# Summing the halves of three tiles of x by DMA instead of four, with ScalarE moving the quarter sums and the instruction lists redrawn

**Profiler page.** How to read it: one execution, slowest core, us unless ns; L and a number is a source line. 1 busy time by engine, 2 the same in 40 slices (tenths; PEclk the granted TensorE clock), 3 DMA queues, 4 the chain that set the end, 5 groups by cost and what they waited for, 6 DMA issues and landing times. The chain is left out here.

```text
span 801.8 us, 12223 instructions
## 1 busy us (share of the span) xinstructions
PE 642.9 (80%) x3860; PEld 528.7 (66%) x3860; DVE 531.2 (66%) x1357; ACT 337.8 (42%) x826; POOL 175.3 (22%) x244
## 2 busy tenths in 40 slices
PE   0353279696988979886989888897989799899996
PEld 0152158584967768675968677675968588688775
DVE  0865849486767876686668764795668767677312
ACT  0000317272553617272555526472555427275651
POOL 1102222222223112322232112322232112311000
PEclk9996558798896959797797959996797959799999
DMA  9996898969696969889596959888597969620011
GB/s 311 322 314 144 234 271 221 277 188 310 170 322 135 320 143 292 241 236 283 168 316 168 328 122 288 237 261 245 159 317 176 333 126 333 143 52 31 5 32 35
DMA packets 64589, 172.55 MB, mean 215 GB/s; under 512 B 4456, under 2 KB 54824, under 8 KB 58378
## 3 DMA queue, kind: packets, MB, share of 16 engines
q1 hardware_dynamic: 32512, 110.11, 37.5%
q0 software_dynamic: 27648, 49.55, 34.0%
q10 hardware_dynamic: 4362, 12.07, 4.4%
HBM read 158.99 MB, written 12.73 MB: 214 GB/s over the span
## 5 line engine op out<-in xcount | busy, mean ns | idle before, releaser
L605 PE MATMUL psO<-W,act 128*112 128x192 f32 x1344 | 283.9, 359 | 14.1 <-ACT act L729 9.1
L892 DVE TENSOR_REDUCE R<-X 128x42 f32<-128x1344 f32 (+1 forms) x112 | 235.3, 2140 | 36.6 <-DMA X<-in_x 36.3
L605 PEld LDWEIGHTS psO<-W,act 128*112 128x112 f32 x1344 | 237.2, 195 | 32.2 <-ACT act L729 14.0
L729 ACT ACTIVATE act<-psF 128x392 f32<-128x392 f32 x192 | 95.4, 497 | 188.3 <-PE psF L593 183.4
L344 POOL DMA_DIRECT2D X<-in_x x64 | 85.2, 1331 | 40.6 <-DMA X<-in_x 33.8
L593 PE MATMUL psF<-Stk,M1S 104*128 104x392 bf16 x192 | 70.6, 368 | 5.1 <-ACT act L729 4.2
L736 ACT ACTIVATE obuf<-psO 112x192 f32<-112x192 f32 x112 | 36.2, 323 | 65.0 <-PE psO L609 64.7
L544 PE MATMUL psS<-FM,UB 64*112 64x196 f32 x192 | 62.1, 503 | 0.1
L482 PE MATMUL psA<-TMR,P 49*98 49x108 f32 x64 | 14.8, 376 | 57.5 <-POOL P L360 57.5
L544 PEld LDWEIGHTS psS<-FM,UB 64*112 64x112 f32 x192 | 51.5, 279 | 10.6 <-issue 8.0
L482 PEld LDWEIGHTS psA<-TMR,P 49*98 49x98 f32 x64 | 10.8, 245 | 62.0 <-POOL P L360 54.8
(11 more groups left out here) (192 smaller groups left out, 906.1 us busy)
## 6 DMA issues: line engine op xcount, KB each, us to landing
X<-in_x SPq DMA_DIRECT2D x48, 1344.0 KB, 10.1
X<-in_x SPq DMA_DIRECT2D x64, 672.0 KB, 10.5
X<-in_x POOLq DMA_DIRECT2D x64, 672.0 KB, 9.7
out<-obuf ACTq DMA_DIRECT2D x16, 588.0 KB, 3.6
patch_sums<-R POOLq DMA_DIRECT2D x16, 147.0 KB, 6.4
Praw<-patch_sums POOLq DMA_DIRECT2D x16, 147.0 KB, 5.7
W1T<-in_w1t ACTq DMA_DIRECT2D x1, 576.0 KB
W<-in_w ACTq DMA_DIRECT2D x1, 576.0 KB
```

Of the source, the lines that this page charges most:

```text
L605: pe.matmul(to, act_sb[u % 2][:, m, i * OT:(i + 1) * OT], W2[:, m, :], start=(m == 0), stop=False)
L729: act.activation(act_sb[u % 2][:, n // 2, (n % 2) * (GT // 2):(n % 2 + 1) * (GT // 2)], psF[:, 0:GT // 2], ACT.Gelu).then_inc(act_F1.sem, 1)
L892: dve.tensor_reduce(R[:, r, t * TQ * N:(t + 1) * TQ * N].rearrange("p (q j) -> p q j", q=TQ), v, AX.XY, ALU.add).then_inc(dve_L, 1)
```

**Old kernel.**

| | before |
|---|---|
| median of 3 runs | 805.67 us |
| profiled execution, its time and its span | 803.36 us, 801.8 us |
| TensorE matmuls busy | 642.9 us (80%) |
| TensorE weight loads busy | 528.7 us (66%) |
| VectorE busy | 531.2 us (66%) |
| ScalarE busy | 337.8 us (42%) |
| GpSimd busy | 175.3 us (22%) |
| mean granted TensorE clock | 0.845 |
| plain loads, queue q1: MB, share of 16 engines | 110.11, 37.5% |
| GpSimd's queue q0: MB, share of 16 engines | 49.55, 34.0% |
| queue q10: MB, share of 16 engines | 12.07, 4.4% |

**Reference program.**

```python
def tok(x, cw):                       # (64,12,224,224) -> (64,196,192)
    pooled = x.reshape(B, C, 14, 16, 14, 16).sum(axis=(3, 5))
    return einsum('bcij,ce->bije', pooled, cw).reshape(B, 196, 192)

def attn(x):                          # x: layernorm of tok
    q, k, v = split(x @ Wqkv_w + Wqkv_b)          # 12 heads of 16
    ctx = softmax(q @ k.T / 4 + causal_mask) @ v
    sel = softmax((x @ sel_w + sel_b) / temperature)[..., 1:]
    idx = top_k(sel, 14)                          # 14 tokens of 196
    return x with (ctx @ out_w + out_b) * sel added at idx

def ffn(x):
    return gelu(x @ in_weight.T + in_bias) @ out_weight      # 192 -> 768 -> 192

h = tok(x, cw);  h = h + attn(layernorm(h));  h = h + ffn(layernorm(h))
```

**Change tried.** Tile 0, 3 and 6 of x have their second half added by DMA, in place of 0, 2, 4 and 6; the other four are loaded whole. ScalarE issues the store and the load back of the quarter sums in place of GpSimd, and the lists of GpSimd, TensorE, ScalarE and VectorE are redrawn. In a list entry the last number is the lag in periods; `A:tm` reads what `P:s` leaves, `P:s` reads what `R:ld` loads.

```diff
@@ -42,7 +42,7 @@
 TQ = 3
 XT = NQ // TQ
 NT = NG * XT
-ADDED = (0, 2, 4, 6)
+ADDED = (0, 3, 6)
 END = NG + 4
 MM = HT + 1
 NF1 = 2 * HT
@@ -383,20 +383,7 @@
                     pool.wait_ge(act_K.sem, act_K.at(g, "M"))
                     pool.tensor_tensor(d2[:, :, :], d1[:, :, :], SP[:, :, 3, :], ALU.subtract).then_inc(pool_K.sem, 1)
 
-            def step_R(g, u, name):
-                r = u % 2
-                if name == "st":
-                    pool.wait_ge(dve_L, XT * g + XT)
-                    by_itself(pool)
-                    pool.dma_start(scratch[bass.ds(g, 1)].rearrange("o p q -> (o p) q"), R[:, r, :]).then_inc(sums_out[r], 16)
-                else:
-                    pool.wait_ge(sums_out[r], landed(g, r))
-                    if exists(g - 2):
-                        pool.wait_ge(pool_P.sem, pool_P.at(g - 2, "q23"))
-                    by_itself(pool)
-                    pool.dma_start(Praw[:, r, :], sums_in[bass.ds(g, 1)].rearrange("o p q -> (o p) q")).then_inc(sums_back[r], 16)
-
-            plan = ("X:2:1 P:s:2 X:4:1 K:v:2 K:d1:2 X:6:1 K:d2:2 X:0:0 R:st:1 R:ld:1 c:s:4").split()
+            plan = ("X:3:1 K:v:2 X:6:1 K:d1:2 K:d2:2 X:0:0 c:s:4 P:s:1").split()
 
             def body(i, k):
                 for what in plan:
@@ -408,8 +395,6 @@
                         add_halves(g, int(step))
                     elif stage == "P":
                         sum_quarters(g, u % 2)
-                    elif stage == "R":
-                        step_R(g, u, step)
                     elif stage == "K":
                         stage_K(g, u, step)
                     elif u % 2:
@@ -608,10 +593,10 @@
                         pe.wait_ge(act_K.sem, act_K.at(g, "k2"))
                     pe.matmul(to, Stk2[u % 2][:, i * OT:(i + 1) * OT], RS[:, :], start=False, stop=True).then_inc(pe_F2.sem, 1)
 
-            plan = ("o:1.2:2 o:2.0:2 o:2.1:2 o:2.2:2 o:3.0:2 o:3.1:2 o:3.2:2 K:tr1:1 S:et:2 f:0:1 K:tr2:1 o:4.0:2 "
-                    "o:4.1:2 S:g:2 A:sl:1 f:1:1 o:4.2:2 f:2:1 at:0:2 f:3:1 at:1:2 at:2:2 f:4:1 o:5.0:2 f:5:1 A:st:1 "
-                    "o:5.1:2 f:6:1 G:ga:1 f:7:1 o:5.2:2 f:8:1 G:u:1 f:9:1 A:tm:0 o:6.0:2 C:xt:2 f:10:1 S:sc:1 "
-                    "o:6.1:2 C:fa:2 o:6.2:2 A:zt:0 f:11:1 C:fb:2 o:0.0:1 o:0.1:1 o:0.2:1 C:f2:2 o:1.0:1 o:1.1:1").split()
+            plan = ("f:0:1 K:tr2:1 S:g:2 A:sl:1 o:4.2:2 f:1:1 at:0:2 f:2:1 at:1:2 f:3:1 at:2:2 o:5.0:2 A:st:1 f:4:1 "
+                    "o:5.1:2 G:ga:1 f:5:1 o:5.2:2 f:6:1 G:u:1 f:7:1 o:6.0:2 f:8:1 C:xt:2 o:6.1:2 C:fa:2 S:sc:1 f:9:1 "
+                    "o:6.2:2 f:10:1 A:tm:0 f:11:1 C:fb:2 o:0.0:1 o:0.1:1 o:0.2:1 o:1.0:1 A:zt:0 o:1.1:1 o:1.2:1 "
+                    "C:f2:2 o:2.0:1 o:2.1:1 o:2.2:1 o:3.0:1 o:3.1:1 S:et:1 o:3.2:1 K:tr1:0 o:4.0:1 o:4.1:1").split()
 
             def body(i, k):
                 for what in plan:
@@ -689,6 +674,17 @@
                         act.wait_ge(pe_F2.sem, pe_F2.at(g - 2, f"o{FT - 1}"))
                     act.activation(by_tile(Stk2[u % 2]), tokens_by_tile(psA[:, :].bitcast(bf16)[0:SK, 0:GT]), ACT.Copy).then_inc(act_K.sem, 1)
 
+            def step_R(g, u, name):
+                r = u % 2
+                if name == "st":
+                    act.wait_ge(dve_L, XT * g + XT)
+                    act.dma_start(scratch[bass.ds(g, 1)].rearrange("o p q -> (o p) q"), R[:, r, :]).then_inc(sums_out[r], 16)
+                else:
+                    act.wait_ge(sums_out[r], landed(g, r))
+                    if exists(g - 2):
+                        act.wait_ge(pool_P.sem, pool_P.at(g - 2, "q23"))
+                    act.dma_start(Praw[:, r, :], sums_in[bass.ds(g, 1)].rearrange("o p q -> (o p) q")).then_inc(sums_back[r], 16)
+
             def step_G(g, u, name):
 
                 act.wait_ge(pe_G.sem, pe_G.at(g, "rs"))
@@ -739,9 +735,9 @@
                     act.dma_start(og[bass.ds(g, 1)].rearrange("o p q -> (o p) q"),
                                   obuf[u % 2][:, :, :].rearrange("p i e -> p (i e)")).then_inc(y_out[u % 2], 16)
 
-            plan = ("S:e1:2 O:0:2 S:e2:2 K:M:1 S:e3:2 S:e4:2 S:e5:2 O:1:2 K:L:1 S:n:2 K:k1:1 O:2:2 S:t:2 K:k2:1 "
-                    "f:0:1 O:3:2 f:1:1 f:2:1 f:3:1 f:4:1 f:5:1 f:6:1 O:4:2 f:7:1 O:5:2 f:8:1 G:rs:1 f:9:1 f:10:1 "
-                    "C:XH:2 C:ga:2 O:6:2 f:11:1 A:fm:0 C:gb:2 A:e:0 K:H:0 S:e0:1").split()
+            plan = ("S:n:2 K:H:1 A:fm:1 A:e:1 K:M:1 O:2:2 K:L:1 S:t:2 K:k1:1 O:3:2 K:k2:1 f:0:1 R:st:0 f:1:1 O:4:2 "
+                    "f:2:1 f:3:1 f:4:1 f:5:1 R:ld:0 f:6:1 f:7:1 C:XH:2 G:rs:1 O:5:2 C:ga:2 f:8:1 f:9:1 O:6:2 f:10:1 "
+                    "f:11:1 C:gb:2 S:e0:1 S:e1:1 S:e2:1 S:e3:1 O:0:1 S:e4:1 S:e5:1 O:1:1").split()
 
             def body(i, k):
                 for what in plan:
@@ -757,7 +753,7 @@
                     elif stage == "f":
                         step_F1(g, u, int(step))
                     else:
-                        {"A": step_A, "G": step_G, "K": step_K, "S": step_S}[stage](g, u, step)
+                        {"A": step_A, "G": step_G, "K": step_K, "R": step_R, "S": step_S}[stage](g, u, step)
 
             weights()
             periods(nc.scalar, body, 6, 2)
@@ -1075,8 +1071,8 @@
                     for m in range(3):
                         weights_heads(m)
 
-            plan = ("A:slots:2 L:0:0 G:ga:2 C:xh:3 G:u:2 A:var:1 A:log:1 A:var2:1 S:sc:2 L:1:0 L:2:0 A:sel:1 S:ri:2 "
-                    "L:3:0 L:4:0 L:5:0 L:6:0 S:g:2 A:top:1 C:os:3 S:at:2").split()
+            plan = ("S:g:3 A:top:2 S:at:3 A:slots:2 G:ga:2 C:xh:3 L:0:0 G:u:2 L:1:0 S:sc:2 A:var:1 A:log:1 A:var2:1 "
+                    "S:ri:2 L:2:0 L:3:0 L:4:0 A:sel:1 L:5:0 L:6:0 C:os:3").split()
 
             def body(i, k):
                 for what in plan:
```

**Predicted.** It took the relay from VectorE's last tile through GpSimd's store, load back and sums to TensorE as the bound. Saving 3.6 less 1.4 us a group over 14 groups gave 31 us: 775 us from 805.67, range 735 to 812.

**Effect.** The kernel now needs 9.0% less time.

The changed kernel takes 731.8 us (median of 4 runs, 729.3 to 734.3) against 804.8 us for the kernel before in the same session: a ratio of 0.9103, 95% interval 0.9041 to 0.9165. That is 73 us less, where 31 us less had been forecast.

The account below looks back on a forecast made before the run.

Parts of the forecast that it names:

- the first mechanism: Ahead of the token multiplication: other TensorE matmuls fill its wait for the quarter sums; most of 3.6 us a group goes.
- TensorE's wait for P: TensorE idle before the token multiplication until GpSimd has stored, reloaded and added quarter sums: 57.5 us in 14 waits.
- the sum: Per group: 3.6 us of wait saved less 1.4 for VectorE's whole tile, 2.2 us; over 14 groups 31 us.
- The whole tile's price: On VectorE, one tile now summed whole: 2935 instead of 1544 ns, 1.4 us more a group.
- the 1.9 us of DMA time: On the queues, half a tile less on the adding one, more on the plain one: about 1.9 us a group less.
- The clock: TensorE's granted clock falls from 1.00 to 0.50 around the wait; no gain counted, since a new gap may lower it.
- the likeliest case: Whole kernel: 775 us from 805.67, with no clock gained; faster by over 1% given 0.74.
- The floor: If the clock held, about 6 us a group less, but VectorE and queues, busy 66% and 76%, cap it near 735 us.
- The strongest way to the other side: ScalarE waits for last sum and store, delaying gelu and TensorE's first product: 3 us a group beyond savings, about 820 us.

**Why the prediction was right in direction and wrong in size.**

The direction and the first mechanism held. The prediction said that TensorE's wait for P, 57.5 us in all, would mostly go because other matmuls now stand ahead of the token multiplication; it fell to 7.7 us. The size failed: 775 us with a range of 735 to 812 was forecast, 731.8 us was measured. The prediction also did not see that VectorE's own waits would go.

**The step that failed is the sum.** It took the wait saved, 3.6 us a group, less 1.4 us for the tile that VectorE now sums whole, and stopped there. (It also multiplied by 14 a wait that it had averaged over 16 groups; 57.5 less 16 times 1.4 is 35 us and not 31, which changes little.) What sets the time is a loop that goes round once a group: VectorE's copy of the token moments, its work up to the last tile's sum, and the relay of store, load back, GpSimd's sums and TensorE's multiplication up to the next copy. The new lists take work out of its first part and let it run while the relay is under way. That part fell from 27.9 to 19.2 us, while the relay grew from 16.6 to 19.7, so a group takes 38.9 in place of 44.5 us. In these 12 groups the 8.7 us are: the softmax's start moved out (1.38 + 1.38 + 0.17, 2.9 us), one whole tile moved out (2.9), VectorE's waits for ScalarE gone (41.4 and 10.6 us in the whole span, 3.5 a group here), its waits for x in this part gone (0.6), against 1.4 for the tile summed whole: 8.5 us.

**The main cause is the two parts of the change together.** Neither does it alone. The old lists with three added tiles took 835.6 us, 30 us more than before. The new lists with four added tiles took 788.3 or 778.7 us, depending on where in GpSimd's list tile 2's adding transfer stands: 17 to 26 us less. Both together took 731.8 us, 73 us less.

**The whole tile's price had the wrong sign.** The prediction charged 1.4 us a group for it and left the 1.9 us of DMA time out of the sum. In the old lists it does cost: the part of the loop that it stands in grew by 1.7 us. In the new lists it does not: the second half of the last tile has landed 1.9 us, at the least 0.6, before VectorE reaches it. With four added tiles and the same lists VectorE got there sooner and then waited, 4.0 us a group where tile 2 was added early, so this part took 21.3 to 21.9 us and not 19.2. (The relay took 1.3 to 1.7 us more as well, which no run explains.) That half landed 11.4 to 12.3 us after its issue, and in the changed kernel 7.7. The number of adding transfers does not explain this by itself: in the old lists the same transfer took 12.0 us with three added tiles and 10.0 with four. What goes with the long landings is the plain loads beside it, 1.7 to 2.5 MB in the other kernels and 0.8 in the changed one. Why they lie elsewhere there is open: SyncE loads a tile anew as soon as VectorE has summed it, so VectorE's order places them, but no run moved them alone.

**The clock was left out of the likeliest case.** It rose from 0.845 to 0.927, and the same matmuls took 54 us less. It is not the cause by itself: with the token multiplication alone put back to its early place in the changed kernel the clock was 0.88, above the 0.845 of the kernel before, and the kernel took 844.8 us, 40 us more than that one. But it was on the loop before. At 376 to 388 us of the kernel before TensorE worked at 0.50 (1.2 GHz), after it had stood nearly idle from 370 to 376; the score matmuls took 4.26 us in place of 2.24, ScalarE got its next product at 388.1 after a wait of 8.4 us, began the exponentials at 393.4, and VectorE waited for them until 397.0.

**The floor was named near 735 us, and the kernel stands at 731.8.** The prediction gave that as the cap "if the clock held", from VectorE's and the queues' busy shares of 66% and 76% but with no working that leads to 735, so its closeness is in part luck, and made it the end of its range instead of a likely case. That VectorE becomes the limit is what the trace shows: its copy of the token moments waits under 0.1 us in 14 of 16 turns. VectorE is now busy 423.6 of the 500 us from 110 to 610 us (85%; before, 406.8 of 570, 71%).

**The strongest way to the other side did not happen.** It was that ScalarE, held by the store and the load back, would delay the gelu. ScalarE does wait for them (23.2 us for the last sum, 14.7 for the store's landing), yet with GpSimd issuing both again the kernel took 732.2 us. The Trainium skill, "DMA: Bandwidth & Descriptors", section "Issuing engine by pattern", calls the queues of the sync and scalar engines generally faster than GpSimd's. The runs here do not show it for these two transfers: the store landed in 8.6 us from ScalarE and 6.3 from GpSimd, the load back in 5.6 and 6.0, and the kernels took the same time.

What stays open: which of the list moves matter singly. The places of the token multiplication and the softmax's start alone gave 19 of the 73 us in the old lists with four added tiles (785.8 us). Nor was four added tiles with the last one's transfer issued earlier tried; it might give back the wait for it.

**What to carry to other kernels.**

Where every engine runs a list once a period, look for the loop that comes back to the same instruction one period later, and measure its parts from the timeline; a move is worth what it takes out of that loop, and work that stands in the shadow of a DMA round trip costs less than its length: here 5.9 us of VectorE's work, the softmax's start and one whole tile, moved there and made that part 3.1 us longer. A price taken in one order ("1.4 us for a tile summed whole") does not carry over to another: here it was +30 us in the old lists and -47 to -57 in the new ones. When two parts of a change share a loop, forecast them together, with the case in which the named floor is reached as a real case.

**What the runs showed of the hardware.**

After 5.5 us without a matmul, up to 375.6 us of the kernel before, TensorE's granted clock was at 0.50 for some 14 us of full work, and the 12 score matmuls took 4.26 us in place of the 2.24 that they take in the changed kernel at 1.00:

```profile
375.62 1.03 PE L482 MATMUL psA<-TMR,P 49*98 49x108 f32 x4 [5.53 <-POOL P L360]
...
378.87 4.26 PE L544 MATMUL psS<-FM,UB 64*112 64x196 f32 x12
```

```profile
374.62 2.24 PE L529 MATMUL psS<-FM,UB 64*112 64x196 f32 x12
```

In the changed kernel a gap of 1.8 us at 378 to 380 us, with more small ones around it, was followed by 0.50 as well:

```profile
379.00:382.00 3.00, 1.53 (x6) 0.92 (x6) 1.90 (x6) 1.09 (x3) 2.09 (x3) 0.63 0.99 371
382.00:385.00 3.00, 3.00 (x10) 2.91 (x11) 2.56 (x18) 2.99 (x9) 0.00 (x0) 0.50 1.02 246
385.00:388.00 3.00, 3.00 (x16) 2.82 (x15) 2.43 (x17) 1.28 (x6) 0.08 (x1) 0.73 0.76 137
```

(Columns: stretch in us and its length; us busy, with the instructions, of TensorE's matmuls and weight loads, VectorE, ScalarE and GpSimd; granted clock; DMA share; GB/s.) In the next turn, at 418 to 430 us, with no wait for P, it stayed at 1.00.

Bytes on the queue of the adding transfers are dear: in the kernel before, GpSimd's queue, which carries them and few others, took 0.69% of the 16 engines' span per MB (34.0% for 49.55 MB) against 0.34% on the plain queue (37.5% for 110.11 MB), about twice as much. Its packets are also about half as large (49.55 MB in 27648 packets against 110.11 in 32512), so that the adding alone is not shown to be the reason.

One adding transfer of 672 KB landed 7.7 us after its issue on average where 0.8 MB of plain loads moved beside it, and 12.3 us after it where 2.2 MB did.
